# Feature buffer of a recommendation tower with the groups of four samples innermost

## Chip, cores and metric

One Trainium2 chip, one core. The metric is the device time of one execution in microseconds (us), from the first to the last instruction.

## The reference, cut to what matters

```python
# B = 512 samples, F = 26 sparse fields, D = 128
e = stack([tbl_f[ids[:, f]] for f in range(26)], axis=1)      # (512, 26, 128)
sd = einsum('bfd,bd->bf', e, dense)
ss = einsum('bfd,bgd->bfg', e, e)                              # Gram matrix of each sample
z = concatenate([dense, sd, ss[:, iu, ju]], axis=1)            # iu, ju: pairs f < g
h = concatenate([z, dense], axis=1)                            # 607 columns
h = maximum(h @ W_top1 + b_top1, 0)                            # 512
h = maximum(h @ W_top2 + b_top2, 0)                            # 256
y = h @ W_top3                                                 # (512, 1)
```

All data are fp32. For each sample all 351 products of pairs among 27 vectors (26 fields and the dense one) are needed, then three dense layers.

## The kernel before

The 512 samples are four tiles of 128 samples. Everything is written out by hand on each engine's queue, with semaphores. Eight of the 26 fields have small tables: they are looked up for all 512 samples at the start by a one-hot product on TensorE (`look_up`, L287 to L307), and lie from then on in `resident`, transposed (128 dimensions on the partitions, samples along the free axis), together with the dense features. The other 18 fields are fetched by one indirect DMA each per tile, 72 in all, issued by GpSimd in one queue (L280), tile after tile, into three buffers `rows0` to `rows2`. Tiles 2 and 3 share `rows2`, so the gathers of tile 3 into a bank wait until TensorE has transposed that bank of tile 2 (L276).

Fields come in five banks of up to four fields (18 = 4+4+4+4+2). `transpose_bank` (L309) transposes a bank's rows on TensorE into a PSUM bank, and `copy_bank` (L201 to L203) copies it from there into the feature buffer `feats`: banks 0, 1, 3 and 4 on ScalarE, bank 2 on VectorE. `place_resident` (L589) copies a tile's nine resident vectors from `resident` into `feats` on VectorE; for tile 0 that is done by L651 and L653. `feats` holds, for each of the 128 dimensions (partitions), 32 groups of four samples, each sample with 32 slots, of which 27 are used.

Sample number s*32 + i of a tile is sample s of group i. In a group the 4 x 32 slots lie behind one another, 512 bytes in all, so a copy that walks along the samples of one field writes one float every 512 bytes; its order of walking is field n, sample s, group i, with i innermost (`by_slot`, L194 to L196).

The Gram stage (L358 to L378) is 32 fp32 matmuls per tile, one for each group of four samples. Both operands come from `feats`: the weights are the group's 123 columns (three samples of 32 slots and one of 27), the moving operand is its 4 x 27 columns. The result holds 27x27 blocks on its diagonal, one per sample. The trace records each fp32 matmul as two loads of weights and two matmuls, so 64 of each per tile. The stage is cut into five chunks with two PSUM buffers. Behind each chunk ScalarE and VectorE copy the diagonal blocks of two samples each into `gram` (L455). When all is copied, VectorE transposes `gram` in two parts (L609), ScalarE and VectorE pack the pairs (L519, L523, L614), TensorE transposes the packed pairs (L398), and they are multiplied by the first layer's weights (L419, 24 recorded instructions per tile), rectified (L535, L628) and multiplied by the second layer's (L331); L595 is the third layer.

TensorE's order in a tile t (`interact_and_classify`, L351): wait for all copies into `feats` of tile t; the Gram matmuls; transposes of banks 0 and 1 of tile t+1 (in tile 0: banks 0 to 3); the second layer of tile t-1; the first layer's part for the dense vector (L347); L398, which also waits for ScalarE's copy of bank 1; the bias (L337, L338); the transposes of bank 2; then L419 with banks 3 and 4 between. Bank copies can go into `feats` only when the Gram matmuls of the tile before are finished.

Of the kernel before, what the change touches and what calls it, by code (L numbers as in the profile page):

```python
# [24 lines left out]
QUAD = 4  # L25
GROUPS = TILE // QUAD

SLOTS = 32
FEATS = FIELDS + 1
# [15 lines left out]
GRAM_ROWS = (QUAD - 1) * SLOTS + FEATS  # L45
# [22 lines left out]
def dlrm_tower(nc, dense, ids_gathered, ids_looked_up, gathered_tables, lookup_tables, w_pairs, w_dense, b1, w2, b2,  # L68
# [10 lines left out]
    with ctx:  # L79
        def sb(name, shape, dt=fp32):  # L80
            return ctx.enter_context(nc.sbuf_tensor(name, shape, dt))
# [4 lines left out]
        def sem(name):  # L86
            return ctx.enter_context(nc.semaphore(name))
# [15 lines left out]
        one_hot = [[sb(f"one_hot{i}_{c}", [LOOKUP_PARTS, BATCH], fp32r) for c in range(LOOKUP_CHUNKS)]  # L103
                   for i in range(2)]
        resident = sb("resident", [128, RESIDENT, BATCH])
        feats = sb("feats", [128, GROUPS, QUAD, SLOTS])
        gram = sb("gram", [128, GROUPS, FEATS])
        gram_by_sample = sb("gram_by_sample", [128, FEATS + DIAGS, SLOTS])
        pairs = sb("pairs", [128, DIAGS, FEATS])
# [49 lines left out]
        padding_set = sem("padding_set")  # L159
# [33 lines left out]

        def by_slot(first, count):  # L194

            return feats[:, :, :, first:first + count].rearrange("p i s n -> p n s i")  # L196

        def samples_apart(view):
            return view.rearrange("p n (s i) -> p n s i", s=QUAD)
# [1 line left out]
        def copy_bank(engine_copy, bank):  # L201
            n = len(slots_of(bank))
            return engine_copy(by_slot(bank * PER_BANK, n), samples_apart(bank_ps[bank][:, 0:n, :]))  # L203
# [82 lines left out]
        def _(pe):  # L286
# [22 lines left out]
            def transpose_bank(t, place, bank):  # L309


                if place == 0 and bank == 2:
                    pe.wait_ge(dense_copied, 1)

                if bank in (2, 3) and place > 0:
                    pe.wait_ge(act_diag_copied, t * CHUNKS - 2)
                    pe.wait_ge(dve_diag_copied, t * CHUNKS - 2)

                tiles_here = t - (PLACES - 2) if place == PLACES - 1 else 1
                pe.wait_ge(gathered[place][bank], tiles_here * (16 * len(slots_of(bank))))  # L320
                for slot in slots_of(bank):
                    last = nc.tensor.transpose(bank_ps[bank][:, slot % PER_BANK, :], rows[place][:, slot, :],  # L322
                                               ident[:, :])
                last.then_inc(bank_transposed, 1)

            def second_layer(t):

                for half, rectified in enumerate((act_h1_rectified, dve_h1_rectified)):
                    pe.wait_ge(rectified, t + 1)
                    for k in range(half * H1, (half + 1) * H1):  # L330
                        last = nc.tensor.matmul(h2_ps[:, 0:HID2], h1_t[:, k, :], w2_sb[:, k, :], start=False,  # L331
                                                stop=(k == J1 - 1))
                last.then_inc(h2_computed, 1)

            def second_layer_bias():

                nc.tensor.matmul(h2_ps[:, 0:HID2], ones_row[:, :], b2_high[:, :], start=True, stop=False)  # L337
                nc.tensor.matmul(h2_ps[:, 0:HID2], ones_row[:, :], b2_low[:, :], start=False, stop=False)  # L338

            def first_layer_of_dense(t, half):  # L340


                pe.wait_ge(weights_loaded, WEIGHT_LOADS)
                pe.wait_ge(w_dense_summed, 1)
                pe.wait_ge(b2_split, 1)
                for j in range(half * H1, (half + 1) * H1):
                    nc.tensor.matmul(h1_ps[:, j // H1, j % H1, :], w_dense2_sb[:, 0, j * 128:(j + 1) * 128],  # L347
                                     resident[:, 0, tile_columns(t)], start=(j % H1 == 0), stop=False,
                                     skip_group_check=True)

            def interact_and_classify(t, led, followed):  # L351

                pe.wait_ge(act_bank_copied, t * len(ACT_BANKS) + len(ACT_BANKS))
                pe.wait_ge(dve_bank_copied, t * len(DVE_BANKS) + len(DVE_BANKS))
                pe.wait_ge(resident_placed, t + 1)
                for chunk in range(CHUNKS):  # L358

                    if chunk == 1 and not led:  # L360
                        pe.wait_ge(lookup_copied, LOOKUPS)
                    if chunk == 1 and led:
                        pe.wait_ge(act_h1_rectified, t)
                        pe.wait_ge(dve_h1_rectified, t)

                    if chunk >= 2:
                        pe.wait_ge(act_diag_copied, t * CHUNKS + min(chunk - 1, 2))
                        pe.wait_ge(dve_diag_copied, t * CHUNKS + min(chunk - 1, 2))
                    for bank in CHUNK_BANKS[chunk]:
                        for at in range(PER_BANK):  # L370
                            i = bank * PER_BANK + at
                            last = nc.tensor.matmul(  # L372
                                gram_ps[bank // 2 % 2][0:GRAM_ROWS, bank % 2,
                                                       at * GRAM_COLS:(at + 1) * GRAM_COLS].rearrange(
                                    "p (s g) -> p s g", s=QUAD),
                                feats[:, i, :, :].rearrange("p s f -> p (s f)")[:, 0:GRAM_ROWS],
                                feats[:, i, :, 0:FEATS], start=True, stop=True)
                    last.then_inc(chunk_computed, 1)  # L378

                early_banks = EARLY_BANKS if led else ROW_BANKS - 1  # L380
                late_banks = LATE_BANKS if led else ROW_BANKS
                if followed:
                    for bank in range(early_banks):
                        transpose_bank(t + 1, 2 if led else 1, bank)
                if led:
                    second_layer(t - 1)
                pe.wait_ge(act_diag_copied, t * CHUNKS + CHUNKS)
                pe.wait_ge(dve_diag_copied, t * CHUNKS + CHUNKS)
                first_layer_of_dense(t, 0)
                if not led:  # L390
                    first_layer_of_dense(t, 1)

                pe.wait_ge(act_pairs_packed, t + 1)
                pe.wait_ge(dve_pairs_packed, t + 1)
                if followed:
                    pe.wait_ge(act_bank_copied, t * len(ACT_BANKS) + (len(ACT_BANKS) + EARLY_BANKS))
                for k in range(PAIR_TILES):
                    last = nc.tensor.transpose(pairs_ps[0:PAIR_ROWS, k // 2, (k % 2) * TILE:(k % 2 + 1) * TILE],  # L398
                                               pairs_flat[:, k * PAIR_ROWS:(k + 1) * PAIR_ROWS], ident[:, :])
                    if k % 2 == 1 or k == PAIR_TILES - 1:  # L400
                        last.then_inc(pairs_turned, 1)

                if led:
                    first_layer_of_dense(t, 1)
                    pe.wait_ge(scored, t)
                second_layer_bias()
                if followed:
                    for bank in range(early_banks, late_banks):
                        transpose_bank(t + 1, 2 if led else 1, bank)

                pe.wait_ge(act_pairs_copied, t + 1)
                for half in range(2):
                    for k in range(PAIR_TILES):
                        if k == PAIR_TILES - 1 and half == 0:
                            pe.wait_ge(dve_pairs_copied, t + 1)
                        if k == PAIR_TILES - 1 and half == 1 and led and followed:
                            transpose_bank(t + 1, 2, ROW_BANKS - 1)
                        for j in range(half * H1, (half + 1) * H1):
                            last = nc.tensor.matmul(h1_ps[:, half, j % H1, :],  # L419
                                                    w_pairs_sb[:, k, j * 128:(j + 1) * 128], pairs_t[:, k, :],  # L420
                                                    start=False, stop=(k == PAIR_TILES - 1), skip_group_check=True)
                    last.then_inc(h1_computed, 1)
                    if half == 0 and led and followed:
                        for bank in range(late_banks, ROW_BANKS - 1):
                            transpose_bank(t + 1, 2 if led else 1, bank)
# [141 lines left out]
        def _(dve):  # L567
# [63 lines left out]


            nc.vector.memset(gram[:, :, :], 0.0)
            nc.vector.memset(feats[:, :, :, FEATS:SLOTS], 0.0).then_inc(padding_set, 1)
            dve.wait_ge(row_number_i_set, 1)
            nc.vector.tensor_scalar(minus_row_number[:, :], row_number_i[:, :], -1.0, None,
                                    ALU.mult).then_inc(minus_row_number_set, 1)
# [61 lines left out]
```

## Time and profile before

| | |
|---|---|
| Three runs | 136.83, 137.5, 138.91 us; median 137.5 us |
| Span of the profiled execution | 136.7 us (its own time is given by this span alone) |
| TensorE matmuls / loads of weights busy | 103.5 / 89.9 us |
| VectorE, ScalarE, GpSimd busy | 70.1, 62.0, 80.6 us |
| Granted TensorE clock, mean | 0.938 |
| Gram stages start at | 48.4, 68.6, 87.3, 110.4 us |

Busy times overlap and don't add up to the span. In the trace's names PE is TensorE's matmuls, PEld its loads of weights, DVE is VectorE, ACT is ScalarE, POOL is GpSimd. A digit in a name is left out, so that `gram_ps` stands for both of its buffers, and also for what is kept in them at other times.

### The profile page before, as it was taken

Reading aid. Unit: us, or ns where it says so; the run is one execution under the profiler, and the core shown is the slowest. Engines: PE = TensorE matmul, PEld = TensorE weight load, DVE = VectorE, ACT = ScalarE, POOL = GpSimd, SP = SyncE. Lnnn points to the kernel's source line nnn. Section 1 sums busy time; section 2 is a strip of 40 time slices with the busy share of each in tenths; the row PEclk is TensorE's granted clock in tenths of the full one; section 3 lists DMA queues with packets and bytes.
Section 4 is the critical chain, followed back from the end, with each engine's and each line's share of the span. In section 5 each row is a group of like instructions: output and inputs, shape, how many; then the busy total and the mean of one; then the engine's idle time right before and its main releaser. Section 6 shows DMA issues by size and latency. Waiting matters only on the chain.

```text
span 136.7 us, 1921 instructions
## 1 busy us (share of the span) xinstructions
PE 103.5 (76%) x666; PEld 89.9 (66%) x666; DVE 70.1 (51%) x148; ACT 62.0 (45%) x119; POOL 80.6 (59%) x79
## 2 busy tenths in 40 slices
PE   6957575779999989639999967797961899969100
PEld 3545454568888789538999956696851889868000
DVE  4379939059999465816045862147561024841100
ACT  4366795884399233745114744137601323421000
POOL 2278888788889877778777777777777300000000
PEclk9999999999999999995599999999999599999955
DMA  2999994741879922112122212122212100000000
GB/s 51 231 282 268 282 256 138 200 128 38 258 200 272 305 77 61 49 48 56 43 54 61 56 41 58 43 53 58 58 38 58 38 5 0 0 0 0 0 0 0
DMA packets 8133, 13.21 MB, mean 97 GB/s; under 512 B 3190, under 2 KB 4343, under 8 KB 8126
## 3 DMA queue, kind: packets, MB, share of 16 engines
q1 hardware_dynamic: 5678, 8.14, 22.1%
q0 software_dynamic: 2304, 4.72, 12.8%
q10 hardware_dynamic: 144, 0.26, 1.0%
q8 instruction: 4, 0.07, 0.2%
q14 instruction: 3, 0.02, 0.1%
HBM read 13.11 MB, written 0.00 MB: 96 GB/s over the span
## 4 chain that ended last, share of the span: by engine, by line
POOL 42%; PE 25%; issue 13%; DMA 7%; DVE 3%; ACT 2%; POOLq 1%; DVEq 0%
POOL rows L280 42%; PE gram_ps L372 10%; PE gram_ps L419 7%; DMA rows<-in_tbl,ids_sb 4%; DMA ids_sb<-in_ids_gathered 4%; DVE gram_by_sample L609 2%; PE gram_ps L322 2%; PE h_ps L331 1%; PE pairs_ps L398 1%; PE gram_ps L347 1%; ACT feats L203 1%; POOLq L79 1%; PE h_ps L337 1%; PE last_bank_ps L322 1%; DVE gram L455 1%
## 5 line engine op out<-in xcount | busy, mean ns | idle before, releaser
L280 POOL DMA_INDIRECT rows<-in_tbl,ids_sb x72 | 79.8, 1109 | 26.0 <-issue 20.7
L372 PE MATMUL gram_ps<-feats 128*123 128x108 f32 x256 | 28.4, 272 | 1.2 <-ACT feats L203 0.7
L372 PEld LDWEIGHTS gram_ps<-feats 128*123 128x123 f32 x256 | 27.8, 188 | 2.0 <-issue 1.5
L575 DVE TENSOR_SCALAR one_hot<-lookup_ids,row_number 125x512 fp32r<-125x512 int32 x52 | 21.4, 480 | 5.2 <-DMA lookup_ids<-in_ids_looked_up 3.0
L455 ACT COPY gram<-gram_ps 27x216 f32<-27x216 f32 (+1 forms) x40 | 11.7, 292 | 20.1 <-PE gram_ps L372 19.8
L455 DVE COPY gram<-gram_ps 27x216 f32<-27x216 f32 (+1 forms) x40 | 13.6, 339 | 13.2 <-PE gram_ps L372 12.6
L300 PE MATMUL gram_ps<-one_hot,table_high 125*128 125x512 f32 x64 | 17.7, 398 | 0.0
L304 PE MATMUL gram_ps<-one_hot,table_low 125*128 125x512 f32 x64 | 17.1, 389 | 0.0
L419 PE MATMUL gram_ps<-pairs_t,w_pairs_sb 117*128 117x128 f32 x96 | 15.3, 323 | 0.0
L419 PEld LDWEIGHTS gram_ps<-pairs_t,w_pairs_sb 117*128 117x128 f32 x96 | 14.7, 239 | 0.1
L304 PEld LDWEIGHTS gram_ps<-one_hot,table_low 125*128 125x128 f32 x64 | 12.0, 188 | 2.5
L322 PE MATMUL gram_ps<-ident,rows 128*128 128x128 f32 x32 | 5.5, 298 | 10.2 <-DMA rows<-in_tbl,ids_sb 10.2
L300 PEld LDWEIGHTS gram_ps<-one_hot,table_high 125*128 125x128 f32 x64 | 11.6, 188 | 2.1
L628 DVE TENSOR_SCALAR h_t<-gram_ps,b_sb 128x128 f32<-128x128 f32 x8 | 2.4, 346 | 18.6 <-PE gram_ps L419 18.6
L322 PEld LDWEIGHTS gram_ps<-ident,rows 128*128 128x128 f32 x32 | 3.7, 150 | 11.8 <-issue 11.5
L471 ACT CAST table_high<-table 125x1024 fp32r<-125x1024 f32 x8 | 8.4, 1047 | 5.7 <-DMA table<-in_tbl 5.7
L581 DVE TENSOR_TENSOR table_low<-table,table_high 125x1024 fp32r<-125x1024 f32 x8 | 9.8, 1221 | 0.7 <-ACT table_high L471 0.7
L496 ACT ACTIVATE distance<-lookup_ids,minus_row_number 125x512 f32<-125x512 int32 x12 | 8.2, 716 | 2.7 <-DMA lookup_ids<-in_ids_looked_up 2.7
L322 PE MATMUL pairs_ps<-ident,rows 128*128 128x128 f32 x32 | 4.6, 278 | 6.3 <-DMA rows<-in_tbl,ids_sb 6.3
L203 ACT COPY feats<-pairs_ps 128x512 f32<-128x512 f32 x8 | 8.4, 1053 | 1.7 <-PE pairs_ps L322 1.7
L322 PEld LDWEIGHTS pairs_ps<-ident,rows 128*128 128x128 f32 x32 | 3.5, 142 | 7.4 <-DMA rows<-in_tbl,ids_sb 7.4
L609 DVE STREAM_TRANSPOSE gram_by_sample<-gram 128x416 f32<-128x416 f32 (+1 forms) x8 | 7.8, 1011 | 0.4
(49 smaller groups left out, 91.3 us busy)
## 6 DMA issues: line engine op xcount, KB each, us to landing
table<-in_tbl SPq DMA_DIRECT2D x8, 448.0 KB
lookup_ids<-in_ids_looked_up SPq DMA_DIRECT2D x7, 256.0 KB, 4.2
rows<-in_tbl,ids_sb POOLq DMA_INDIRECT x72, 2.6
w_pairs_sb<-in_w_pairs SPq DMA_DIRECT2D x1, 702.0 KB
w_sb<-in_W_top SPq DMA_DIRECT2D x1, 512.0 KB
w_dense_sb<-in_w_dense SPq DMA_DIRECT2D x1, 512.0 KB
table<-in_tbl SPq DMA_DIRECT2D x8, 52.0 KB
lookup_ids<-in_ids_looked_up ACTq DMA_DIRECT2D x1, 256.0 KB, 4.6
```

Of the source, the lines that this page charges most:

```text
L203: return engine_copy(by_slot(bank * PER_BANK, n), samples_apart(bank_ps[bank][:, 0:n, :]))
L280: nc.gpsimd.indirect_dma_start(out=rows[place][:, slot, :], out_offset=None, in_=gathered_tables[slot], in_offset=bass.IndirectOffsetOnAxi ...
L300: nc.tensor.matmul(lookup_ps[j % 2], table_high[j % SPLIT_BUFFERS][:, c * DIM:(c + 1) * DIM], one_hot[j % 2][c][:, :], start=(c == 0), sto ...
L304: last = nc.tensor.matmul(lookup_ps[j % 2], table_low[j % SPLIT_BUFFERS][:, c * DIM:(c + 1) * DIM], one_hot[j % 2][c][:, :], start=False, ...
L322: last = nc.tensor.transpose(bank_ps[bank][:, slot % PER_BANK, :], rows[place][:, slot, :], ident[:, :])
L372: last = nc.tensor.matmul(gram_ps[bank // 2 % 2][0:GRAM_ROWS, bank % 2, at * GRAM_COLS:(at + 1) * GRAM_COLS].rearrange("p (s g) -> p s g", ...
L419: last = nc.tensor.matmul(h1_ps[:, half, j % H1, :], w_pairs_sb[:, k, j * 128:(j + 1) * 128], pairs_t[:, k, :], start=False, stop=(k == PA ...
L455: return engine_copy(gram[SLOTS * s:SLOTS * s + FEATS, first * PER_BANK:(first + n) * PER_BANK, :].rearrange("p (c q) g -> p c q g", c=n), ...
L471: nc.scalar.copy(table_high[j % SPLIT_BUFFERS][:, :], table[j % TABLE_BUFFERS][:, :]).then_inc(table_high_split, 1)
L575: nc.vector.tensor_scalar(one_hot[j % 2][c][:, :], lookup_ids[0:LOOKUP_PARTS, j, :], row_number[0:LOOKUP_PARTS, c:c + 1], None, ALU.is_equ ...
L581: nc.vector.tensor_tensor(table_low[j % SPLIT_BUFFERS][:, :], table[j % TABLE_BUFFERS][:, :], table_high[j % SPLIT_BUFFERS][:, :], ALU.sub ...
L609: nc.vector.transpose(gram_by_sample[:, first:end, :], gram[:, :, first:end].rearrange("p i g -> p g i")).then_inc(gram_turned, 1)
```

## The change

The order of the axes of `feats` becomes sample of the group, slot, group: the 32 groups are innermost. A copy along the samples of a field now writes runs of 32 floats that lie together. The two operands of a Gram matmul are now columns that lie 32 floats, 128 bytes, apart; there are as many of them as before, in the same order. The clearing of the unused slots writes the same number of floats. Nothing else is changed: no instruction is added, removed or moved, and no wait.

```diff
-        feats = sb("feats", [128, GROUPS, QUAD, SLOTS])
+        feats = sb("feats", [128, QUAD, SLOTS, GROUPS])
...
         def by_slot(first, count):
-            return feats[:, :, :, first:first + count].rearrange("p i s n -> p n s i")
+            return feats[:, :, first:first + count, :].rearrange("p s n i -> p n s i")
...
-                                feats[:, i, :, :].rearrange("p s f -> p (s f)")[:, 0:GRAM_ROWS],
-                                feats[:, i, :, 0:FEATS], start=True, stop=True)
+                                feats[:, :, :, i].rearrange("p s f -> p (s f)")[:, 0:GRAM_ROWS],
+                                feats[:, :, 0:FEATS, i], start=True, stop=True)
...
-            nc.vector.memset(feats[:, :, :, FEATS:SLOTS], 0.0).then_inc(padding_set, 1)
+            nc.vector.memset(feats[:, :, FEATS:SLOTS, :], 0.0).then_inc(padding_set, 1)
```

## Rows read from the trace of the kernel before

**Rows 1.** The page: busy time by engine, and the granted clock in 40 slices.
```profile
PE 103.5 (76%) x666; PEld 89.9 (66%) x666; DVE 70.1 (51%) x148; ACT 62.0 (45%) x119; POOL 80.6 (59%) x79
...
PEclk9999999999999999995599999999999599999955
```

**Rows 2.** The chain that ended last: shares by engine; pieces (start us, us, what).
```profile
POOL 42%; PE 25%; issue 13%; DMA 7%; DVE 3%; ACT 2%; POOLq 1%; DVEq 0%
...
110.37 7.14 PE gram_ps L372 x64
118.20 1.94 DVE gram_by_sample L609 x2
```

**Rows 3.** Timeline, 80 to 107 us, GpSimd and VectorE (start us, us, what, idle before).
```profile
80.43 1.42 POOL L280 DMA_INDIRECT rows<-in_tbl,ids_sb  x1 [0.30 <-issue]
...
80.66 1.27 DVE L589 COPY feats<-resident 128x1152 f32 x1
...
84.66 0.94 POOL L280 DMA_INDIRECT rows<-in_tbl,ids_sb  x1 [0.30 <-PE gram_ps L322]
...
106.42 0.94 POOL L280 DMA_INDIRECT rows<-in_tbl,ids_sb  x1 [0.30 <-issue]
```

**Rows 4.** Timeline, 48 to 76 us and 122 us, TensorE.
```profile
48.35 6.96 PEld L372 LDWEIGHTS gram_ps<-feats 128*123 128x123 f32 x64 [0.95 <-issue]
...
60.30 0.63 PE L322 MATMUL gram_ps<-ident,rows 128*128 128x128 f32 x4 [2.99 <-DMA rows<-in_tbl,ids_sb]
...
63.61 5.18 PE L419 MATMUL gram_ps<-pairs_t,w_pairs_sb 117*128 117x128 f32 x24
...
68.62 7.03 PE L372 MATMUL gram_ps<-feats 128*123 128x108 f32 x64
...
122.12 2.75 PEld L419 LDWEIGHTS gram_ps<-pairs_t,w_pairs_sb 117*128 117x128 f32 x24
```

**Rows 5.** Timeline, 79 to 88 us, TensorE from one Gram stage to the next.
```profile
79.83 0.39 PEld L398 LDWEIGHTS pairs_ps<-ident,pairs 128*117 128x117 f32 x3 [1.32 <-ACT feats L203]
...
83.66 0.63 PE L322 MATMUL gram_ps<-ident,rows 128*128 128x128 f32 x4 [0.44 <-DMA rows<-in_tbl,ids_sb]
...
85.94 0.44 PE L322 MATMUL last_bank_ps<-ident,rows 128*128 128x128 f32 x2 [0.76 <-DMA rows<-in_tbl,ids_sb]
...
87.25 7.10 PE L372 MATMUL gram_ps<-feats 128*123 128x108 f32 x64 [0.42 <-ACT feats L203]
```

**Rows 6.** Groups by line and form, the Gram matmuls (busy us, mean ns | idle before).
```profile
L372 PE MATMUL gram_ps<-feats 128*123 128x108 f32 x256 | 28.4, 272 | 1.2 <-ACT feats L203 0.7 <-DVE feats L653 0.6
L372 PEld LDWEIGHTS gram_ps<-feats 128*123 128x123 f32 x256 | 27.8, 188 | 2.0 <-issue 1.5 <-ACT feats L203 0.4
```

**Rows 7.** Groups by line and form, copies on ScalarE and VectorE.
```profile
L455 DVE COPY gram<-gram_ps 27x216 f32<-27x216 f32 x24 | 9.2, 384 | 11.6 <-PE gram_ps L372 11.4
L203 ACT COPY feats<-pairs_ps 128x512 f32<-128x512 f32 x8 | 8.4, 1053 | 1.7 <-PE pairs_ps L322 1.7
...
L479 ACT COPY resident<-gram_ps 128x512 f32<-128x512 f32 x8 | 4.6, 580 | 5.7 <-DVE feats L653 3.0 <-PE gram_ps L304 2.7
...
L455 DVE COPY gram<-gram_ps 27x108 f32<-27x108 f32 x16 | 4.4, 272 | 1.6 <-PE gram_ps L372 1.2
...
L203 DVE COPY feats<-gram_ps 128x512 f32<-128x512 f32 x4 | 4.2, 1061 | 6.5 <-PE gram_ps L322 6.5
...
L589 DVE COPY feats<-resident 128x1152 f32 x2 | 2.5, 1259 | 0.0
...
L203 ACT COPY feats<-last_bank_ps 128x256 f32<-128x256 f32 x4 | 2.4, 600 | 2.3 <-PE last_bank_ps L322 2.3
L523 ACT COPY pairs<-gram_by_sample 128x182 f32<-128x182 f32 x4 | 2.1, 523 | 1.8 <-DVE gram_by_sample L609 1.8
...
L519 ACT COPY gram_by_sample<-gram_by_sample 128x351 f32<-128x351 f32 x4 | 1.9, 484 | 1.6 <-DVE gram_by_sample L609 1.2
...
L527 ACT COPY pairs_t<-pairs_ps 117x256 f32<-117x256 f32 x4 | 1.5, 372 | 4.4 <-PE pairs_ps L398 4.4
```

## The prediction

> **What bounds the kernel now.** I read the page's busy times first, then the chain of waits, then the timeline of the two spots where the chain changes engine. No engine is full: TensorE's matmuls are busy 76% of the span at a granted clock near full for most of it [rows 1]. The chain that ended last lies for 42% on GpSimd and for 25% on TensorE [rows 2]. So the reader is to see two halves: up to about 107 us the 72 gathers set the pace, and behind the last of them it is TensorE's tail of tile 3, that is a Gram stage of 7.14 us and then 19.2 us (136.7 less 117.5) of turning, packing and layers.
>
> The 18 gathers of tile 3 start at 84.66 and the last at 106.42, one every 1.28 us with only the usual 0.30 us between them: none waits for TensorE [rows 3]. TensorE in turn waits for gathered rows before most Gram stages: 2.99 us ahead of bank 3 of tile 1 [rows 4], 0.44 and 0.76 us ahead of banks 3 and 4 of tile 2 [rows 5]. TensorE therefore has some spare time in each tile, and the question is whether the change takes more than that.
>
> **The copies: what is removed.** ScalarE's rate is read from two lengths of one form. Writing one float every 512 bytes, 512 elements take 1053 ns and 256 take 600: (1053 - 600)/256 = 1.77 ns each. Writing runs, 512 take 580 and 256 take 372: 0.81 ns each [rows 7]. The new copies write runs of 128 bytes, so I price them by the second pair: 580 and 372 ns, which saves 0.47 us on each of 12 full banks and 0.23 on each of 4 half ones. For VectorE the copies at L455 give (384 - 272)/108 = 1.04 ns per element on a base of 160, so bank 2 would take 0.69 us in place of 1.06. L589 takes 1.26 us for 1152 elements [rows 7], already near one element a cycle of that kind; it lies between no change and half, 0.6 us. I take 0.9.
>
> Where do these lie? In tile 1 TensorE waits 1.32 us at L398 for ScalarE's copy of bank 1, with one full copy before it on ScalarE [rows 5]; 0.5 us of that wait goes. The last copy ahead of a Gram stage is bank 4's: 0.23 us goes. All others stand beside TensorE or wait for gathers. One side effect: the gather that ran under L589 took 1.42 us and not 0.94 [rows 3], so a shorter L589 may give GpSimd's queue up to 0.5 us back, in four places (0 to 1.7 us together; I take 0.8). Left alone, the copies are worth 0.8 + 0.2 = 1.0 us of the span, with bounds 0.2 and 2.1.
>
> **The Gram matmuls: what is added.** A stage's 64 recorded pairs take 6.96 us [rows 4], that is 109 ns for each load of 123 columns and matmul of 108. The means of 188 and 272 ns [rows 6] are latencies of single instructions that overlap, so the pace is taken from the stage and not from them. No row has TensorE reading at a stride. The nearest is a copy on ScalarE that reads one float every 132 bytes: L523 takes 523 ns for 182 elements. L519, the same engine from the same memory in runs, takes 484 for 351, so with 0.81 ns each its base is 484 - 284 = 200, and L523 pays (523 - 200)/182 = 1.77 ns per element [rows 7]. That is the same number as for strided writes. It looks like a price of the memory for each element that lies apart, 0.96 ns above a packed one, and not like one engine's habit.
>
> Carried over to TensorE, the weights are the longer operand: 123 x 0.96 = 118 ns more, a pace of 227 ns, and 64 x 227 = 14.5 us a stage in place of 7.1. If the weights' stride cost nothing and only the moving operand's did, 108 x 1.77 = 191 ns, 12.2 us. The bound below is no cost, 7.1 us. The bound above is that TensorE reads the moving operand twice in a recorded matmul: 2 x 191 = 382 ns, 24.5 us, or with the weights read twice too 2 x 227 = 454 ns, 29 us. I take 14.5, since the one strided read in the trace costs exactly this.
>
> Here two rules of the Trainium skill pull apart. The trace's side is above: 1.77 against 0.81 ns [rows 7]. SBUF — State Buffer, in Door 1: The DMA port swizzle, says that memory comes in lines of 16 bytes, that at least two accesses should fall into a line, and that each step to another line pays; four-byte elements 128 bytes apart meet a new line each time. It speaks against this change and its result would be of the forecast's kind. TensorE: Matmul & The Clock Gate, LDWEIGHTS (loading the stationary operand), gives a load the time P/1.2 ns for P columns, with no term for where they lie; by that the stage would stay near 7.1 us. ScalarE's rows agree with the first; no row decides it for TensorE.
>
> **The sum.** Let g be the duration of a Gram stage. Gram stage 0 starts near 48.3 us as now; the lookups ahead of it end on TensorE.
> - From its end to stage 1 it is now 68.6 - 55.5 = 13.1 us. With a longer g the gathers of tile 1 are there: 3.0 us of waiting goes. The 24 instructions of L419 took 5.18 us at the half clock behind that wait and 2.75 at the full one at 122 us [rows 4]: 2.4 us goes, if the clock stays up. That leaves 7.7.
> - From stage 1 to stage 2 it is 87.25 - 75.65 = 11.6 us [rows 4, 5]; less 0.44 and 0.76 of waits for gathers, 0.5 at L398, and 0.2 of the last copy, 9.7. I take the same for stage 2 to 3.
> - Behind stage 3 there are 19.2 us as now.
>
> The sum is 48.3 + 7.7 + 2 x 9.7 + 19.2 + 4g = 94.6 + 4g, as long as TensorE sets the time. At 14.5 it is 152.6 us. The gathers can't undo it: stage 3 can start no earlier than some 109.4 us by them (110.4 now, less the 1.0 above), which gives 109.4 + g + 19.2 = 128.6 + g. The two lines cross at g = 11.3. At g = 14.5, stage 1 ends at 85.0 and bank 0 of tile 2 is transposed at 85.6; GpSimd's first gather of tile 3 wants it at 84.66 [rows 3] and is held 1 us, late by little and still covered, since stage 2 ends at 109.2. So of the 4 x 7.4 = 29.6 us added, about 14 disappear in waits that exist now, and what is late next is TensorE itself. The three runs have their median 0.8 us above the profiled span of 136.7, so the forecast is 153 us, 11% slower.
>
> **The rivals.**
> - *TensorE reads at a stride for free (not slower).* It takes a recorded matmul 109 ns for 108 columns, about 1 ns per column, while one line's worth of price is 1.77 ns on other engines; if its operand paths fetch ahead, the price may be covered. For it: the engine has buffers of its own for weights, since loads and matmuls overlap in full [rows 6]. Against it: 1.77 is more than 1. Then g stays 7.1, the gathers set the time, and only the copies count: 128.6 + 7.1 = 135.7 span, 136.5 as a median, from 135.3 to 137.3. It decides up to a pace of 169 ns (g = 10.8, 139.4 us), where the loss passes 2%.
> - *The clock falls too (slower still).* If the array, fed half as fast, is granted 1.2 GHz and not 2.4, all that lies between the stages is dearer: L419 by 2.4 us a tile [rows 4] and the transposes, dense part and second layer by as much again in sum, some 3.5 us in each of four tiles: 153 + 14 = 167 us. For it: the clock now drops behind each longer wait of TensorE [rows 1]. Against: TensorE would be issuing without a gap.
> - *Every column is fetched twice.* g = 24.5 to 29, 94.6 + 4g = 193 to 211 us. Only the two records for each fp32 matmul hint at it; they are already in the 64.
> - *Only one operand pays, or it pays less.* g = 10.8 to 13, 139.5 to 147.5 us.
>
> **Chances.** The forecast 0.50, free reading 0.32, a partial price 0.08, clock 0.06, double fetch 0.04. The forecast's own range is 147.5 to 158: by a per-column price between 1.6 and 1.9 ns and 2 us of unknown in the three intervals. The other likely case lies on the other side of no change, so the range must reach to it: 135.0 to 158, with about 0.12 outside. Within 2% of 137.5 (134.75 to 140.25, about what a measurement of this kernel can tell from no change) falls most of the free case, 0.28; a larger gift from the copies and GpSimd than the 2.1 us bound is needed for faster by over 2%, 0.04; slower has the remaining 0.68.
>
> **What would show it.** In the new profile: L203's ScalarE copies at about 580 ns and 372, VectorE's at 690, L589 below 1.26 us; the 64 recorded Gram matmuls of a stage in 14.5 us (13 to 15); stage 1 starting near 70.5, stage 2 near 95, stage 3 near 119; no wait of TensorE for gathered rows after tile 0's; GpSimd held once, near 85 us. The forecast is wrong if a stage still takes 7 us, if it takes over 20, or if the granted clock shows fives during or right behind the Gram stages.

## The result, and the profile after

The changed kernel takes 154.31 us in the median (153.52 to 156.79, four runs), against 137.45 before: 12.5% slower, ratio 1.125, 95% interval 1.115 to 1.135. The forecast was 153. The ratios here and below leave out executions in a second, slower state of the chip, in which any of these kernels takes some per cent longer. The profiled execution has a span of 153.0 us and a time of 154.74: what lies around a span is 1.74 us.

The page after, busy time by engine, the granted clock in slices, and the chain by engine:

```profile
PE 129.2 (84%) x666; PEld 116.8 (76%) x666; DVE 67.5 (44%) x148; ACT 55.9 (37%) x119; POOL 80.5 (53%) x79
...
PEclk9959999999999999999999999959999978999985
...
PE 60%; POOL 15%; DMA 7%; issue 6%; DVE 6%; ACT 2%; DVEq 0%
```

TensorE's matmul time went from 103.5 to 129.2 us [rows 1], while VectorE's and ScalarE's fell by 2.6 and 6.1 us. The chain has changed hands: 60% of it is TensorE and 15% GpSimd, where it was 25 and 42 [rows 2]. The reader should see from this alone that the gathers no longer set the time.

Groups by line and form after (busy us, mean ns | idle before), for the Gram matmuls and the copies into the buffer:

```profile
L372 PE MATMUL gram_ps<-feats 128*123 128x108 f32 x256 | 58.8, 405 | 0.7 <-DVE feats L653 0.5 <-ACT feats L203 0.2
L372 PEld LDWEIGHTS gram_ps<-feats 128*123 128x123 f32 x256 | 58.0, 324 | 1.4 <-issue 1.2 <-ACT feats L203 0.2
...
L203 ACT COPY feats<-pairs_ps 128x512 f32<-128x512 f32 x8 | 4.7, 584 | 2.9 <-PE pairs_ps L322 2.8
...
L203 DVE COPY feats<-gram_ps 128x512 f32<-128x512 f32 x4 | 2.7, 686 | 6.8 <-PE gram_ps L322 6.8
...
L589 DVE COPY feats<-resident 128x1152 f32 x2 | 1.6, 818 | 0.0
...
L203 ACT COPY feats<-last_bank_ps 128x256 f32<-128x256 f32 x4 | 1.5, 374 | 0.8 <-PE last_bank_ps L322 0.8
```

They answer to [rows 6, 7]: the Gram group doubled, from 28.4 to 58.8 us, and the bank copies are as priced: 584 ns (forecast 580), 374 (372), 686 (690). L589 takes 818 ns, where the forecast had 900 between bounds of 600 and 1259.

The timeline after, TensorE's stages and the one gather that was held (start us, us, what, idle before); then three pieces of the chain of waits (start us, us, what):

```profile
50.48 14.49 PEld L372 LDWEIGHTS gram_ps<-feats 128*123 128x123 f32 x64 [0.87 <-issue]
...
50.52 14.71 PE L372 MATMUL gram_ps<-feats 128*123 128x108 f32 x64 [0.47 <-DVE feats L653]
...
69.07 0.56 PE L398 MATMUL pairs_ps<-ident,pairs 128*117 128x128 f32 x3 [1.20 <-ACT feats L203]
...
72.94 14.64 PE L372 MATMUL gram_ps<-feats 128*123 128x108 f32 x64
...
88.79 0.95 POOL L280 DMA_INDIRECT rows<-in_tbl,ids_sb  x1 [4.22 <-PE pairs_ps L322]
...
91.31 0.59 PE L398 MATMUL pairs_ps<-ident,pairs 128*117 128x128 f32 x3 [0.69 <-ACT feats L203]
...
96.91 14.72 PE L372 MATMUL gram_ps<-feats 128*123 128x108 f32 x64 [0.20 <-ACT feats L203]
...
110.18 0.94 POOL L280 DMA_INDIRECT rows<-in_tbl,ids_sb  x1 [0.30 <-issue]
...
145.29 0.08 DVE L595 DVE_READ_ACCUMULATOR weighted<-h_ps,w_sb 128x1 f32 x1
```
```profile
96.91 14.73 PE gram_ps L372 x64
...
120.77 14.75 PE gram_ps L372 x64
136.20 1.94 DVE gram_by_sample L609 x2
```

A stage takes 14.5 us by its loads (6.96 before [rows 4]). The waits for gathered rows ahead of banks 3 and 4 [rows 5] are gone; what TensorE still waits for between stages is ScalarE's copy ahead of L398, 1.20 us in tile 0 and 0.69 in tiles 1 and 2. The last gather starts at 110.18, 3.8 us later than before [rows 3], with stage 2 still running until 111.6: it is late and costs nothing.

Because runs differ by some microseconds in the lookups at the start (stage 0 starts anywhere from 46.7 to 52.9 us in the profiles of this study), I compare below also the stretch from the start of Gram stage 0 to VectorE's last instruction. The forecast's sum without its first and last terms says 37 + 4g for it (7.7 + 2 x 9.7 + 9.9, and g a stage; 9.9 us is what the kernel before takes from the end of stage 3 to that instruction), when TensorE sets the time. After: 145.37 - 50.48 = 94.9; the sum says 95.0. Before: 79.0.

### The profile page after: what moved, and what is told of

Its sections match the earlier page's. It is cut to its first block, busy times and chain, and to the rows that moved or that the text cites. A ratio compares the mean times of both kernels' runs of the same rounds, so it can differ in the third digit from the quotient of the medians.

```text
span 153.0 us, 1921 instructions
## 1 busy us (share of the span) xinstructions
PE 129.2 (84%) x666; PEld 116.8 (76%) x666; DVE 67.5 (44%) x148; ACT 55.9 (37%) x119; POOL 80.5 (53%) x79
## 4 chain that ended last, share of the span: by engine, by line
PE 60%; POOL 15%; DMA 7%; issue 6%; DVE 6%; ACT 2%; DVEq 0%
PE gram_ps L372 38%; POOL rows L280 15%; PE gram_ps L419 7%; DVE gram_by_sample L609 4%; PE gram_ps L300 4%; PE gram_ps L304 4%; DMA rows<-in_tbl,ids_sb 3%; DMA ids_sb<-in_ids_gathered 3%; PE pairs_ps L398 2%; PE gram_ps L322 1%; PE h_ps L331 1%; DVE gram L455 1%; ACT feats L203 1%; PE gram_ps L347 1%; PE last_bank_ps L322 1%
## 5 line engine op out<-in xcount | busy, mean ns | idle before, releaser
L372 PE MATMUL gram_ps<-feats 128*123 128x108 f32 x256 | 58.8, 405 | 0.7 <-DVE feats L653 0.5
L372 PEld LDWEIGHTS gram_ps<-feats 128*123 128x123 f32 x256 | 58.0, 324 | 1.4 <-issue 1.2
L455 DVE COPY gram<-gram_ps 27x216 f32<-27x216 f32 (+1 forms) x40 | 13.6, 339 | 42.9 <-PE gram_ps L372 42.7
L300 PE MATMUL gram_ps<-one_hot,table_high 125*128 125x512 f32 x64 | 18.8, 419 | 0.0
L300 PEld LDWEIGHTS gram_ps<-one_hot,table_high 125*128 125x128 f32 x64 | 12.4, 202 | 2.3
L419 PE MATMUL gram_ps<-pairs_t,w_pairs_sb 117*128 117x128 f32 x96 | 12.1, 276 | 0.0
L419 PEld LDWEIGHTS gram_ps<-pairs_t,w_pairs_sb 117*128 117x128 f32 x96 | 11.3, 192 | 0.1
L331 PE MATMUL h_ps<-w_sb,h_t 128*128 128x256 f32 x32 | 7.7, 383 | 0.0
L479 ACT COPY resident<-gram_ps 128x512 f32<-128x512 f32 x8 | 4.7, 584 | 7.7 <-PE gram_ps L304 4.3
L505 ACT ACTIVATE one_hot<-distance 125x512 fp32r<-125x512 f32 x12 | 7.1, 624 | 0.3
```

The lines of the kernel that those rows point to most:

```text
L300: nc.tensor.matmul(lookup_ps[j % 2], table_high[j % SPLIT_BUFFERS][:, c * DIM:(c + 1) * DIM], one_hot[j % 2][c][:, :], start=(c == 0), sto ...
L372: last = nc.tensor.matmul(gram_ps[bank // 2 % 2][0:GRAM_ROWS, bank % 2, at * GRAM_COLS:(at + 1) * GRAM_COLS].rearrange("p (s g) -> p s g", ...
L419: last = nc.tensor.matmul(h1_ps[:, half, j % H1, :], w_pairs_sb[:, k, j * 128:(j + 1) * 128], pairs_t[:, k, :], start=False, stop=(k == PA ...
L455: return engine_copy(gram[SLOTS * s:SLOTS * s + FEATS, first * PER_BANK:(first + n) * PER_BANK, :].rearrange("p (c q) g -> p c q g", c=n), ...
```

## The experiments

**Which operand pays.** In three kernels one or both operands of the changed kernel are read packed, from other columns of the same buffer. The instructions are the same, the products are of other vectors.

```diff
 # e1: weights packed            (e3: both edits)
-    feats[:, :, :, i].rearrange("p s f -> p (s f)")[:, 0:GRAM_ROWS],
+    feats_flat[:, i * QUAD * SLOTS:i * QUAD * SLOTS + GRAM_ROWS],
 # e2: moving operand packed
-    feats[:, :, 0:FEATS, i], start=True, stop=True)
+    feats_flat[:, i * QUAD * SLOTS:(i + 1) * QUAD * SLOTS].rearrange(
+        "p (s f) -> p s f", s=QUAD)[:, :, 0:FEATS], start=True, stop=True)
```

> The changed kernel with the Gram matmuls' weights read from 123 floats that lie together (other columns of the buffer, so the products are of other vectors), the moving operand still 128 bytes apart. Theory A, each operand has its own stream and the slower one sets the pace, 1.77 ns for each element that lies apart: the moving operand's 108 give 191 to 213 ns a recorded matmul, a Gram stage of 12.2 to 13.6 us. Rival B, the moving operand alone sets the pace: nothing changes, 14.5 us. Rival C, the two operands share one stream and their prices add up (117 ns added, split as 123 to 108): 109 + 55 = 164 ns, 10.5 us. Time by 94.6 + 4g: 143 to 149 us by A, 152.6 by B, 137 to 140 by C.

> The changed kernel with the moving operand read in four runs of 27 floats (other columns of the buffer), the weights still 128 bytes apart. Theory A (two streams, the longer one binds): the stage stays at 14.5 us and the time at that of the changed kernel. Rival B (the moving operand sets the pace): 7.0 us a stage, and 135.7 us. Rival C (prices add): 109 + 62 = 171 ns, 10.9 us a stage, 138 to 140 us.

> The changed kernel with both operands of the Gram matmuls read packed (other columns of the buffer, so the products are not the samples' Gram matrices); the copies into the buffer as in the change. My theory: Gram stages at 7.0 us again, copies of 0.58 and 0.69 us, time 128.6 + 7.1 = 135.7 us of span, 0.7% under the kernel before (bounds 0.2 to 2.1 us). Rival: faster copies bring 3 us or more, so that the time falls under 134.5 us, and the change had two large parts and not one.

The first Gram stage of each, from the timelines of e1, e2 and e3:

```profile
52.16 11.71 PEld L374 LDWEIGHTS gram_ps<-feats 128*123 128x123 f32 x64 [0.87 <-issue]
```
```profile
47.89 13.58 PEld L374 LDWEIGHTS gram_ps<-feats 128*123 128x123 f32 x64 [0.87 <-issue]
```
```profile
46.67 6.96 PEld L374 LDWEIGHTS gram_ps<-feats 128*123 128x123 f32 x64 [0.87 <-issue]
```

The moving operand alone: 11.71 us, 183 ns a recorded matmul, 1.69 ns for each of its 108 columns. The weights alone: 13.58 us, 212 ns, 1.73 for each of 123. Neither: 6.96, as before the change. This is theory A's form, two streams of which the slower binds. B needed 14.5 in e1 and 7.0 in e2, C needed 10.5 and 10.9. A is not exact, though: it asked for 12.2 to 13.6 us in e1 and for an unchanged 14.5 in e2. With both apart the pace is 226 ns, 14 more than the slower one alone, and that rest is not explained by any run. So the two operands are nearly, but not quite, independent. The ratios to the kernel before are 1.051 (1.028 to 1.075) for e1, 1.100 (1.086 to 1.114) for e2, 0.988 (0.976 to 1.000) for e3. The stretch follows 37 + 4g, in us: e1 84.1 (sum 83.8), e2 91.0 (91.3).

e3 answers a second question, what the copies are worth by themselves: 1.2%, some 1.7 us, where 0.7% was forecast. Its interval runs from nothing to 3.3 us, so e3 alone does not exclude the rival's 3 us. Its median of 134.2 us lies under the rival's 134.5, but the kernel before was faster beside it too (down to 134.66 us), so the ratio decides.

**The reads without the new copies.** The old buffer, with its old copies, and both operands read 128 bytes apart:

```diff
-    feats[:, i, :, :].rearrange("p s f -> p (s f)")[:, 0:GRAM_ROWS],
-    feats[:, i, :, 0:FEATS], start=True, stop=True)
+    feats_flat.rearrange("p (f i) -> p f i", i=GROUPS)[:, 0:GRAM_ROWS, i],
+    feats_flat.rearrange("p (s f i) -> p s f i", s=QUAD, i=GROUPS)[:, :, 0:FEATS, i],
+    start=True, stop=True)
```

> The kernel before with only the reads of the Gram matmuls changed: both operands 128 bytes apart in the old buffer (other columns, so the products are of other vectors), the copies as before. My theory: a stage of 14.5 us, and as TensorE now sets the time, the slow copies come onto the path: 0.5 us at L398 and 0.2 at bank 4 in each of three intervals, 152.6 + 2.1 = 154.7 us of span, 1 to 2% above the changed kernel. Rival: the copies stay hidden, and the time is that of the changed kernel within 0.5%.

The median is 155.05 us, the ratio 1.141 (1.128 to 1.155), and the stages take 14.5 us. The reads alone give the whole loss. Whether the slow copies add to it the times couldn't say, so this kernel and the changed one were run again on one chip.

> The changed kernel once more, beside the next one on the same chip, to compare these two. From the start of Gram stage 0 to the last result on VectorE 37 + 4 x 14.5 = 95 us, by the law of the sum without what lies ahead of it and behind it.

> The kernel before with only the reads of the Gram matmuls 128 bytes apart, once more. If the slow copies lie on the path once TensorE sets the time, the stretch from Gram stage 0 to the last result is 1.8 to 2.1 us longer than in the changed kernel, 97 us, and the time about 1.3% longer; if they stay hidden, both are equal.

The medians are 154.71 and 155.74 us, but the ratios to the kernel before, 1.132 (1.121 to 1.142) and 1.130 (1.115 to 1.145), don't separate them. The profiles do. Timeline of the changed kernel in e7, first stage and last result; then of e8, with its wait at the pairs' transposes:

```profile
50.18 14.49 PEld L372 LDWEIGHTS gram_ps<-feats 128*123 128x123 f32 x64 [0.87 <-issue]
...
145.01 0.08 DVE L595 DVE_READ_ACCUMULATOR weighted<-h_ps,w_sb 128x1 f32 x1
```
```profile
48.91 14.50 PEld L374 LDWEIGHTS gram_ps<-feats 128*123 128x123 f32 x64 [0.95 <-issue]
...
90.61 0.39 PEld L400 LDWEIGHTS pairs_ps<-ident,pairs 128*117 128x117 f32 x3 [1.32 <-ACT feats L205]
...
96.39 14.50 PEld L374 LDWEIGHTS gram_ps<-feats 128*123 128x123 f32 x64 [0.58 <-issue]
...
145.46 0.08 DVE L597 DVE_READ_ACCUMULATOR weighted<-h_ps,w_sb 128x1 f32 x1
```

The stretch is 94.9 us in e7 and 96.6 in e8: 1.7 us of copies come onto the path once TensorE sets the time, at the two places that the prediction named. The wait at L398 is 0.43 us longer in each of the three intervals, the one for the last copy ahead of a stage 0.22 longer in two of them. The kernel with the old copies and reads 16 bytes apart, below, has 96.7. e4's own profile has 98.3: its last two intervals are those of e8, and in its first, where TensorE was granted half the clock for some 3 us, 1.6 us more passed. Where the gathers set the time, the copies are mostly hidden.

**What "apart" means.** The old buffer and copies, the operands read at steps of 2, 3 and 4 floats (here for k):

```diff
-    feats[:, i, :, :].rearrange("p s f -> p (s f)")[:, 0:GRAM_ROWS],
-    feats[:, i, :, 0:FEATS], start=True, stop=True)
+    feats_flat[:, i:i + k * (GRAM_ROWS - 1) + 1:k],
+    feats_flat[:, i:i + k * QUAD * SLOTS].rearrange("p (s f k) -> p s f k", s=QUAD, k=k)[:, :, 0:FEATS, 0],
+    start=True, stop=True)
```

> The kernel before with both operands of the Gram matmuls read at a step of 2 floats (8 bytes; other columns of the buffer), copies as before. Theory L, the price is for each new line of 16 bytes, about 1.67 ns, and two elements share a line: 123 x 0.83 = 102 ns, under the pace of 109, so the stage stays at 7.0 us. Rival D, anything but packed pays in full: 14.5 us. Time by L: that of the kernel before.

> The same at a step of 3 floats (12 bytes). Theory L: four elements lie in three lines, 123 x 3/4 x 1.67 = 154 ns and 7 more, 10.3 us a stage, and by 128.6 + g a span of 139 us, since the gathers would still set the time. Rival T, a threshold at 16 bytes: free below it, 7.0 us. Rival D: 14.5 us.

> The same at a step of 4 floats (16 bytes). Theory L and the threshold: each element in a line of its own, 14.5 us a stage, as at 128 bytes, and a span of 152 to 157 us. Rival G, the price grows with the distance between elements: clearly under 14.5 us here, for example half of the added 7.5.

The first stage of each, from the three timelines, in that order:

```profile
49.79 7.38 PEld L374 LDWEIGHTS gram_ps<-feats 128*123 128x123 f32 x64 [0.95 <-issue]
```
```profile
50.71 10.89 PEld L374 LDWEIGHTS gram_ps<-feats 128*123 128x123 f32 x64 [0.95 <-issue]
```
```profile
50.71 14.50 PEld L374 LDWEIGHTS gram_ps<-feats 128*123 128x123 f32 x64 [0.95 <-issue]
```

16 bytes cost what 128 cost, so between these two distance doesn't matter, and G is out. 12 bytes cost 10.89 us, so there is no threshold at 16, and 8 bytes nearly nothing, so D is out. The stage follows the number of 16-byte pieces touched: four elements touch three at a step of 3, and 3/4 of 14.50 is 10.88; half of it at a step of 2 is 7.25, just above the packed 6.96, and 7.38 was measured. Smaller pieces would cost the full price at a step of 2, larger ones less at a step of 4. Theory L's form holds; its numbers were low, 7.0 for step 2 and 10.3 for step 3, the latter since I had built it from the weights alone. The spans were 133.8, 140.9 and 155.6 us (one run each, 135.52, 142.63 and 157.42 us). Step 3 is the case near the crossing of the two lines of the sum: 128.6 + 10.9 = 139.5, and 37 + 4 x 10.9 = 80.6 plus 1.7 for old copies gives a stretch of 82.3, measured 82.1. Both lines lie so close there that it doesn't tell them apart.

**A layout with both.** If two elements in 16 bytes are enough for both sides, pairs of groups innermost serve both: the copies write runs of two floats, the matmuls read at 8 bytes.

```diff
-        feats = sb("feats", [128, GROUPS, QUAD, SLOTS])
+        feats = sb("feats", [128, GROUPS // 2, QUAD, SLOTS, 2])
...
-            return feats[:, :, :, first:first + count].rearrange("p i s n -> p n s i")
+            return feats[:, :, :, first:first + count, :].rearrange("p h s n l -> p n s h l")
...
-            return view.rearrange("p n (s i) -> p n s i", s=QUAD)
+            return view.rearrange("p n (s h l) -> p n s h l", s=QUAD, l=2)
...
-                                feats[:, i, :, :].rearrange("p s f -> p (s f)")[:, 0:GRAM_ROWS],
-                                feats[:, i, :, 0:FEATS], start=True, stop=True)
+                                feats[:, i // 2, :, :, i % 2].rearrange("p s f -> p (s f)")[:, 0:GRAM_ROWS],
+                                feats[:, i // 2, :, 0:FEATS, i % 2], start=True, stop=True)
...
```

> The feature buffer with pairs of groups innermost: the copies write runs of 2 floats, one every 1024 bytes, and the Gram matmuls read at 8 bytes. Theory L: both sides have two elements in a line, so ScalarE's bank copies take 0.58 to 0.65 us in place of 1.05 and the Gram stage stays at 7.0 us; the time is that of the run with fast copies and packed reads, 0 to 2.5% under the kernel before. Rival: a copy needs a longer run, or its fourth axis costs, and stays at 1.05 us; then the time is that of the kernel before within 0.5%.

> Pairs of groups innermost, once more. If copies at 0.6 us and the shorter L589 are worth 1 us where the gathers set the time: ratio 0.985 to 1.0 to the kernel before, and the gathers that run under L589 near 1.1 us in place of 1.42. If they are worth nothing, 1.0.

> The changed kernel with packed reads of other columns, once more, beside the pairs of groups on the same chip. The stage is 7.0 us here and 7.3 there, the copies the same within 0.03 us: the same time within 1 us, which would say that the pairs layout has all that the change's copies give.

Groups by line and form of e6, and the first stage in its timeline:

```profile
L204 ACT COPY feats<-pairs_ps 128x512 f32<-128x512 f32 x8 | 4.8, 604 | 2.6 <-PE pairs_ps L323 2.5
...
L204 DVE COPY feats<-gram_ps 128x512 f32<-128x512 f32 x4 | 2.8, 688 | 7.2 <-PE gram_ps L323 7.2
```
```profile
48.70 7.33 PEld L373 LDWEIGHTS gram_ps<-feats 128*123 128x123 f32 x64 [0.87 <-issue]
```

The layout does what it should: copies at 604 and 688 ns, a fourth axis and all, and a first stage of 7.33 us. The time hardly moves. In the first comparison the medians were 137.7 against 139.67 us, and no ratio can be given. In the second, with twelve runs, the ratio is 0.997 (0.990 to 1.003). e10 had a median of 138.44 us beside 138.32 before and 137.59 in e9, and again no ratio can be given. So e10 neither confirms e3's 1.2% nor refutes it, and whether pairs of groups have all that the change's copies give is not told either. With the pairs layout the faster copies are worth at most 1% under the gathers, and that is not told from nothing; no version here clearly beats the kernel before.

Two more things can be read from e9's timeline. The gathers that run under VectorE's copy of the resident vectors, and the last Gram stage behind its wait for gathered rows:

```profile
59.79 1.20 POOL L281 DMA_INDIRECT rows<-in_tbl,ids_sb  x1 [0.30 <-issue]
...
96.23 1.35 POOL L281 DMA_INDIRECT rows<-in_tbl,ids_sb  x1 [0.30 <-issue]
...
103.00 0.63 PE L323 MATMUL gram_ps<-ident,rows 128*128 128x128 f32 x4 [3.30 <-DMA rows<-in_tbl,ids_sb]
...
106.60 7.52 PEld L373 LDWEIGHTS gram_ps<-feats 128*123 128x123 f32 x64
```

Those gathers take 1.20 and 1.35 us, and the one of tile 2 the usual 0.94, where 1.1 was expected; in the kernel before they take 1.30, 1.42 and 1.42. So GpSimd's queue gets some 0.65 us back over these three. And the last stage takes 7.52 us: behind the wait the granted clock fell to half, into the start of the stage. With packed reads or pairs and the new copies this stage took 8.07 (e3), 9.26 (e6) and 9.04 us (e10), against 6.96 in the kernel before, where the stretch of half clock ended by the start of the stage. It may have taken part of what the copies give; no run separates the two.

## Why the prediction was right

By its own steps, with the span of the profiled execution (152.6 forecast, 153.0 measured):

- *The Gram stage.* 14.5 forecast, 14.5 measured by the loads and 14.6 to 14.7 by the matmuls, 0.8 us more over the four stages. The carrying-over of ScalarE's 1.77 ns to TensorE was right (1.73 for weights, 1.69 for the moving operand). It was right also by a cancellation: 118 ns were added to a pace of 109 that already contained the packed read, and the real pace of the weights alone is 212, not 227; the 14 ns that make up the rest come with the second operand, which the sum didn't have. Of the two rules of the Trainium skill that pulled apart, SBUF — State Buffer (Door 1: The DMA port swizzle), with lines of 16 bytes of which each should serve two accesses, is the one that the trace bears out: 7.38 us with two elements in a line, 14.50 with one (e5). TensorE: Matmul & The Clock Gate, LDWEIGHTS (loading the stationary operand), gives 123/1.2 = 102 ns for a load, an estimate by its rule; e2's pace of 212 ns differs, and the measurement decides.
- *The intervals.* 7.7, 9.7 and 9.7 us forecast; 72.94 - 65.23 = 7.7, then 9.3 and 9.1 measured. The wait for gathers and the half clock at L419 behind stage 0 went as said, but the 7.7 is right by luck. The sum left out TensorE's wait of 1.20 us at L398 in tile 0, which in the kernel before lay hidden behind the wait for rows. It also left out a further wait for rows of 0.31 us and about 1 us in the short groups between the stages, and these went too, which makes up for it. In tile 1 the wait at L398 is 0.69 us (0.88 by the loads, where 1.32 - 0.5 = 0.8 was left). The last two intervals are 0.9 us shorter together than in the sum.
- *Ahead of stage 0.* 48.3 forecast, 50.5 measured. The start lies at 46.7 in e3, with the same copies, and at 52.9 in e4, with the old ones, so this is the spread of the start and not an effect of the change that these runs can show. The forecast had no term for it.
- *Behind stage 3.* 19.2 forecast, 17.5 measured, of which 9.9 to VectorE's last instruction against 9.9 before. The rest, which the prediction counted as turning, packing and layers, is the writing of the output, 7.6 us here and 9.3 before. So the span is right to 0.4 us partly by luck: 2.2 us more ahead of stage 0 and 0.8 more in the stages stand against 0.9 less between them and 1.7 less behind.
- *From span to median.* I added 0.8; what lies around a span is 1.74. The median was above 153 for this reason.
- *GpSimd held once.* Forecast 1 us near 85, measured 4.2 at 88.8. Mis-sized because stage 1 ended 2.6 us later than in the sum, by its later start, and because from its end to the gather it took 1.2 us and not 0.6. It stayed covered, as said.
- *Copies.* The durations of the bank copies were right. For GpSimd's queue, 0.8 us was taken and some 0.65 seen in e9. The worth of it all, forecast as 1.0 us with bounds 0.2 and 2.1 where gathers set the time, is 0.4 us by e9 (0.997, 0.990 to 1.003: from 1.3 us gained to 0.5 lost; its stages are 0.4 us longer each, of which the last counts), and 1.2%, 1.7 us, by e3, once. Both lie in those bounds, and the first is not told from nothing.
- *The slices of half clock.* The prediction named them as a sign against it, during or right behind the Gram stages. They came, inside stages 2 and 3, and the stages were no longer. This sign was wrong.

Of the rivals, free reading is excluded by the stage of 14.5 us and by e3, where packed reads alone bring 6.96 back; double fetch and a partial price by the 14.5; and the clock's by the intervals, which came out no longer than in the sum.

## What to carry to other kernels

Count the 16-byte pieces that an access touches and not its elements: with fp32, ScalarE, the bank copies on VectorE and TensorE's two operands all paid about 1.7 to 1.8 ns for each new piece (VectorE (1061 - 160)/512 with the prediction's base), at distances from 16 bytes (TensorE) to 512 (the copies). It is not one price for every instruction: VectorE's L589, from `resident`, wrote 1152 floats 512 bytes apart in 1259 ns, 1.09 ns each. It gained 0.38 ns a float by the change where VectorE's bank copies gained 0.73 (1061 to 686 ns for 512), and no run says why. A layout is a bargain between writers and readers: here a tile's six copies gained a third to a half each, and its 64 recorded matmuls doubled; two elements to a piece served both. And a faster copy beside a slower queue is worth little until the engine behind it sets the time: here 1.7 us there, and 0.4 us, not told from nothing, under the gathers.

## What was not expected of the hardware

TensorE's granted clock fell to half inside Gram stages though it issued without a gap, and the pace did not change. Windows of the changed kernel in stage 3 (us; busy and count of TensorE's matmuls, its loads, VectorE, ScalarE and GpSimd; then the granted clock, and last the DMA share and GB/s):

```profile
122.00:124.00 2.00, 2.00 (x10) 2.00 (x10) 0.00 (x0) 0.00 (x0) 0.00 (x0) 1.00 0.04 8
124.00:126.00 2.00, 2.00 (x11) 2.00 (x10) 0.77 (x2) 0.66 (x2) 0.00 (x0) 0.51 0.00 0
```

Ten or eleven matmuls in 2 us at 2.4 GHz and at 1.2 GHz alike: a stage bound by its reads doesn't feel the clock. A packed stage does. Windows of e3, stage 2, which took 8.93 us and not 6.96:

```profile
85.00:87.00 2.00, 2.00 (x12) 2.00 (x12) 0.00 (x0) 0.00 (x0) 1.62 (x2) 0.50 0.22 64
...
91.00:93.00 2.00, 2.00 (x21) 2.00 (x21) 1.31 (x4) 1.14 (x4) 1.39 (x3) 1.00 0.14 39
```

12 in 2 us at half clock, 21 at full. Why the clock fell with TensorE busy is open: in e7, the same kernel, it fell in the same two stages, and in the strided stages of e2, of e8 and of the step of 4 it stayed full.

The second surprise is the small coupling of the two operands: 183 and 212 ns alone, 226 together.
